# Opening of a macaron layer on eight cores: two tiles of sums evicted by ScalarE, gate rows and weights requested behind tiles of x, eight further homes for sums

## The chip, the cores and the metric

One Trainium2 chip (trn2), all 8 of its cores. Every core computes one of the 8 sequences of the batch (2048 tokens of width 1024) with the same weights, and no core waits for another. The metric is the device time in microseconds of the slowest core. The kernel is written instruction by instruction: each engine has its own program, and all order between engines is in semaphores.

## The reference, cut to what matters

```python
x = x + 0.5 * ffn(layernorm(x), ...)
x = x + attention(layernorm(x), ...)
x = x + 0.5 * ffn(layernorm(x), ...)

def ffn(x, gate_w, w1, b1, w2, b2, sw1, sb1, sw2, sb2):
    top1 = argmax(softmax(x @ gate_w.T))                 # one of two experts for each token
    h = relu(masked_by(top1, x) @ w1 + b1)               # hidden width 4096
    routed = (h @ w2 + b2).sum(experts)
    shared = relu(x @ sw1 + sb1) @ sw2 + sb2             # hidden width 4096, every token
    return routed + shared
```

The change touches only the beginning of the first ffn: the layernorm of x, the choice of the expert, and the shared part over 1536 of its 4096 hidden columns (three slices of 512).

## The kernel before

Each engine runs four stages in turn: opening, routed 0, mixed, routed 1. The opening is what is edited. Its 2048 tokens are 16 tiles of 128 tokens, in four strips of 4 tiles.

**What is computed in the opening.** VectorE takes the statistics of each tile of x, normalises it to a bf16 row (`dve_norms`, L512: statistics at L517, L518 and L520, the inverse root at L477 to L497 once for a group of 2 or 4 tiles, the rows at L527) and computes the gate of each tile (`dve_gate`, L530: L532 and L536). TensorE turns the rows (`turn`, L652), ScalarE copies the turned tile out (`turned`, L716) into the strip `lnT`. `mm1(st)` (L670) makes the hidden values of a strip: 12 groups c of 8 matmuls, in PSUM banks 0 to 3, which ScalarE evicts with a Relu (L730). `mm2(st)` (L690) makes the sums of a strip: 8 output groups g (4 tiles of two halves each) of 12 matmuls, in PSUM banks 4 and 5 in turn, which VectorE copies out (`evict`, L756). SP stores a finished tile of sums to `x1pd` (L798).

**Orders written out by hand.** TensorE: turn(0) to turn(3), mm1(0) with turn(4) to turn(7) ahead of its groups c = 8 to 11, mm1(1) with turn(8) to turn(11) in the same places, mm2(0) with turn(12) to turn(15) ahead of its groups 4 to 7, the ranks for the sort (L634, L636), mm1(2), mm2(1), mm1(3), mm2(2), mm2(3). In mm2 a group g waits until group g - 2 has left its bank (L682). VectorE: norms of tiles 0 and 1, then 2 and 3, a wait for `s_small` (the gate rows and biases, L767), the halved biases that the first Relu needs (L768), the difference of the gate rows, gates of tiles 0 to 3, then norms and gates of tiles 4 to 7, 8 to 11, 12 to 15, and only then evict(0), the sort, evict(1) to evict(3). ScalarE: three DMA requests (biases, two gate rows gw of 512 KB each as broadcast), turned(0) to turned(3), relu(0), relu(1), turned(12) to turned(15), relu(2), relu(3).

**Queues.** SP asks for tiles 0 to 7 of x (512 KB each, L793), waits for a row of ids of POOL (L808), stores strip 0 of `lnT` (L803), asks for tiles 8 to 11, stores strip 1, asks for tiles 12 to 15, stores tiles 0 to 3 of sums, strip 2 of `lnT`, tiles 4 to 7 of sums, then issues the four DMA transposes of the sorted rows (L827), stores strip 3, and last the tiles 8 to 15 of sums. POOL asks for the shared weights `wsh(k, part)` (L842; slice k of 0 to 2, part 0 for mm1 and part 1 for mm2; 1024 KB in bf16 each, cast from f32): (0,0) at once, (1,0) after tile 2 of x, (2,0) after tile 4, all of part 1 after tile 7; then 16 scatters of rows, and the first routed weights (L889).

**Homes.** The sums of a tile wait in SBUF for their store in one of three homes (`X1P_HOME`, P1RING = 3), tile t in home t modulo 3, so tile t waits for the store of tile t - 3 (L753). x has a ring of eight places, tile t in place t modulo 8 (`xring`). In the routed stage VectorE accumulates in a region that lies over that ring and over the homes' neighbours, and it first waits for all stores (L1078); POOL waits for them too before it loads a row into one of the homes (L898 to L900). The routed stage's first matmul is at L961.

Of the kernel before, what the change touches and what calls it, by code (L numbers as in the profile page):

```python
# [15 lines left out]
D = 1024  # L16
# [215 lines left out]
def build():  # L232
# [32 lines left out]
    with es:  # L265
# [51 lines left out]
        s_p1st = [sem(f"s_p1st{k}") for k in range(P1RING)]  # L317
# [23 lines left out]
        s_oev = sem("s_oev")  # L341

# [59 lines left out]
        def xres(t):  # L402
            return vf(X1P_HOME[t % P1RING], D)
# [239 lines left out]
        def pe_open(t):  # L643
# [31 lines left out]
            def mm2(st):  # L675
                for j in range(4):
                    for h in range(2):
# [3 lines left out]
                        if g >= 2:  # L681
                            t.wait_ge(s_oev, g - 1)  # L682
# [25 lines left out]
        def act_open(s):  # L708
# [24 lines left out]
            for src, dst in ((b1h[:, :], b1raw[:, :]),  # L733
                             (gw[0:1, :].partition_broadcast(128), vf(WD, D)),
                             (gw[1:2, :].partition_broadcast(128), vf(AVR, D))):
                s.dma_start(out=dst, in_=src).then_inc(s_small, 16)
# [3 lines left out]
            relu(1)  # L740
            for tt in range(12, 16):
                turned(tt)
# [3 lines left out]
        def dve_open(v):  # L746
            def evict(st):
                for j in range(4):
                    tt = st * 4 + j
                    for h in range(2):  # L750
                        g = tt * 2 + h
                        if h == 0 and tt >= P1RING:
                            v.wait_ge(s_p1st[tt % P1RING], 16 * (tt // P1RING))  # L753
                        v.wait_ge(s_om2, g + 1)
                        half = xres(tt)[:, h * 512:(h + 1) * 512]
                        v.tensor_copy(half, bank(4 + g % 2)).then_inc(s_oev, 1)  # L756
# [31 lines left out]
        def sp_open(sy):  # L788
# [7 lines left out]
            def store_res(tt):  # L796
                sy.wait_ge(s_oev, 2 * tt + 2)
                sy.dma_start(out=x1pd[tt * 128:(tt + 1) * 128, :], in_=xres(tt)).then_inc(  # L798
                    s_p1st[tt % P1RING], 16)
# [33 lines left out]
        def pool_open(g):  # L833
# [12 lines left out]
            shared(0, 0)  # L846
# [7 lines left out]
            g.wait_ge(s_x[2], 16)  # L854
            shared(1, 0)
            g.wait_ge(s_x[4], 16)
# [5 lines left out]
            for k in range(NSH):  # L862
# [29 lines left out]
        def pool_routed(g, f):  # L892
            nq = len(SLICES[f])

            if f == 0:
                g.wait_ge(s_om2, 32)
                pool_slice(g, 0, 1)
                for k in range(P1RING):  # L898
                    g.wait_ge(s_p1st[k], 16 * len(range(k, 16, P1RING)))
# [27 lines left out]
        def pe_routed(t, f):  # L927
# [94 lines left out]
            if f == 0:  # L1022
                t.wait_ge(s_orelu, 48)
                t.wait_ge(s_oev, 32)
# [49 lines left out]
        def dve_routed(v, f):  # L1074
            regs = expert_regs(v, edv)
            nq = len(SLICES[f])
            if f == 0:
                for k in range(P1RING):  # L1078
                    v.wait_ge(s_p1st[k], 16 * len(range(k, 16, P1RING)))
# [230 lines left out]
        def pool_mixed(g):  # L1310
# [16 lines left out]
            def tile_shared(tt):  # L1327
                g.wait_ge(s_p1st[tt % P1RING], 16 * (tt // P1RING + 1))
# [423 lines left out]
```

## Time and profile before

| | us |
|---|---|
| median of 3 runs | 2647.39 |
| lowest and highest | 2645.81, 2868.98 |
| the profiled execution | 2643.97 |
| its span, first to last instruction, slowest core (core 4) | 2642.3 |
| spans of the 8 cores | 2622.6 to 2642.3 |
| granted TensorE clock of core 4, mean over the span | 0.962 |

| engine of core 4 | busy us | share |
|---|---|---|
| TensorE (matmul) | 2394.8 | 91% |
| VectorE | 1127.0 | 43% |
| ScalarE | 824.8 | 31% |
| GpSimd | 187.2 | 7% |

The profile is of one execution; all times within it count from the first instruction. Its own time, 2643.97, is the one to which differences worked out from its rows belong. The opening ends where the first matmul of the routed stage starts, at 244.68 us. In the profile PE is TensorE, DVE VectorE, ACT ScalarE, POOL GpSimd and SP SyncE; a q behind the name means the DMA requests that this engine issues. `big` is the one SBUF buffer in which nearly everything lies, `ps` is PSUM.

### The profile page before, as it was taken

What the parts mean: (1) busy time and instruction counts of PE and PEld (TensorE: products, weight loads), DVE (VectorE), ACT (ScalarE), POOL (GpSimd) and SP (SyncE); (2) the same over time, 40 slices, a digit from 0 to 9 for tenths busy, and PEclk for the clock granted to TensorE, in tenths of its full rate; (3) what the DMA queues carried; (4) which work ended last, traced back from release to release, by engine and by line L of the source; (5) the groups of instructions that cost most, each with busy time, mean ns of one, the idle gap of its engine ahead of it and who ended that gap; (6) DMA issues with size and microseconds to landing.
All of it is one profiled execution on the core that took longest, in us unless ns stands there. A gap on an engine that the chain in (4) does not pass through costs nothing.

```text
span 2642.3 us, 41293 instructions; the slowest of 8 cores (2622.6 to 2642.3 us)
## 1 busy us (share of the span) xinstructions
PE 2394.8 (91%) x12097; PEld 1050.1 (40%) x12338; DVE 1127.0 (43%) x1998; ACT 824.8 (31%) x1521; POOL 187.2 (7%) x260
## 2 busy tenths in 40 slices
PE   5698999999988698989989999998879999979997
PEld 2343555555443222323323333333334455535554
DVE  6511555555573334434344334243224434444334
ACT  2220121112110066666656666640011121111211
POOL 0020000000001111001000000001200000010002
PEclk9899999999899899999999999999989999989999
DMA  9387244444489746145153322305940333363333
GB/s 203 111 188 163 37 71 69 71 68 71 72 213 179 160 103 142 53 112 124 33 124 84 65 80 49 108 37 141 213 83 1 64 69 72 74 156 81 65 65 128
DMA packets 158115, 264.05 MB, mean 100 GB/s; under 512 B 110686, under 2 KB 110686, under 8 KB 146017
## 3 DMA queue, kind: packets, MB, share of 16 engines
q0 software_dynamic: 33120, 169.96, 30.8%
q1 hardware_dynamic: 124370, 90.34, 13.2%
q8 instruction: 130, 2.13, 0.3%
q10 hardware_dynamic: 432, 1.10, 0.1%
q14 instruction: 63, 0.52, 0.1%
HBM read 259.13 MB, written 71.44 MB: 125 GB/s over the span
## 4 chain that ended last, share of the span: by engine, by line
PE 73%; DMA 9%; DVE 7%; issue 5%; SPq 3%; ACT 2%; DVEq 0%; POOL 0%; ACTq 0%; POOLq 0%
PE ps L961 22%; PE ps L998 21%; PE ps L1483 7%; PE ps L1472 7%; PE ps L1426 4%; PE ps L1442 4%; PE ps L690 2%; DMA big<-x 2%; PE ps L1509 2%; PE ps L1500 2%; ACT big L1531 2%; DMA big<-restd,tab 2%; SPq L827 2%; SPq L1301 1%; DMA x1bd<-big 1%
## 5 line engine op out<-in xcount | busy, mean ns | idle before, releaser
L961 PE MATMUL ps<-big 128*128 128x512 bf16 (+1 forms) x3421 | 787.0, 333 | 28.9 <-DMA big<-xs 24.2
L998 PE MATMUL ps<-big 128*128 (+1 forms) x2603 | 776.5, 379 | 25.7 <-DVE big L1154 18.0
L1531 ACT ACTIVATE big<-ps 128x1024 bf16<-128x1024 f32 x512 | 519.6, 1020 | 450.4 <-PE ps L1428 450.2
L1154 DVE TENSOR_TENSOR big<-ps,big 128x512 f32<-128x512 f32 x488 | 334.1, 690 | 433.9 <-PE ps L998 433.5
L961 PEld LDWEIGHTS ps<-big 128*128 (+1 forms) x3456 | 334.4, 98 | 398.2 <-issue 55.7
L1071 ACT ACTIVATE big<-ps,b1p 128x512 bf16<-128x512 f32 (+1 forms) x256 | 155.4, 632 | 917.4 <-PE ps L961 917.4
L998 PEld LDWEIGHTS ps<-big 128*128 128x128 bf16 x2688 | 262.6, 98 | 244.8 <-issue 56.9
L1472 PE MATMUL ps<-big 128*128 128x512 bf16 x1235 | 304.0, 391 | 52.3 <-DVE big L1585 15.4
L1483 PE MATMUL ps<-big 128*128 128x512 bf16 x1237 | 301.5, 389 | 36.5 <-DVE big L1596 17.0
L1575 DVE TENSOR_SCALAR big<-ps,b1raw 128x512 bf16<-128x512 f32 x160 | 118.9, 750 | 230.0 <-PE ps L1472 228.6
L1472 PEld LDWEIGHTS ps<-big 128*128 128x128 bf16 x1280 | 118.6, 100 | 226.5 <-issue 109.3
L1483 PEld LDWEIGHTS ps<-big 128*128 128x128 bf16 x1280 | 119.1, 99 | 208.5 <-issue 87.3
L1071 ACT ACTIVATE big<-ps,b1half 128x256 bf16<-128x256 f32 (+1 forms) x176 | 90.2, 526 | 288.1 <-PE ps L961 270.1
L1426 PE MATMUL ps<-big 64*128 64x512 bf16 x512 | 162.8, 387 | 6.5 <-ACT big L1531 1.9
L1428 PE MATMUL ps<-big 64*128 64x512 bf16 x512 | 163.3, 388 | 0.0
L1442 PE MATMUL ps<-big 128*64 128x512 bf16 x1024 | 160.9, 394 | 1.2 <-DVE big L1558 1.2
L1585 DVE SCALAR_TENSOR_TENSOR big<-ps,big 128x512 f32<-128x512 f32 x64 | 43.9, 690 | 270.0 <-PE ps L1483 242.5
L1150 DVE SCALAR_TENSOR_TENSOR big<-ps,half,big 128x512 f32<-128x512 f32 x124 | 91.2, 749 | 90.2 <-PE ps L998 88.8
L690 PE MATMUL ps<-big 128*128 128x512 bf16 x375 | 87.3, 390 | 21.3 <-DVE big L756 20.8
L1531 ACT ACTIVATION_READ_ACCUMULATOR big<-ps 128x1 f32 x512 | 101.6, 198 | 0.0
L889 POOL DMA_DIRECT2D big<-wr x64 | 34.3, 558 | 904.8 <-PE ps L998 764.7
L670 PE MATMUL ps<-big 128*128 128x512 bf16 x375 | 86.9, 388 | 1.8 <-ACT big L716 1.3
(146 smaller groups left out, 1184.1 us busy)
## 6 DMA issues: line engine op xcount, KB each, us to landing
big<-wr POOLq DMA_DIRECT2D x64, 1024.0 KB, 18.2
big<-wsh POOLq DMA_DIRECT2D x12, 1024.0 KB, 16.9
big<-x SPq DMA_DIRECT2D x16, 512.0 KB, 21.5
x1pd<-big SPq DMA_DIRECT2D x16, 512.0 KB, 3.6
r1s<-big SPq DMA_DIRECT2D x16, 512.0 KB, 9.5
big<-x POOLq DMA_DIRECT2D x16, 512.0 KB, 4.2
big<-x1pd POOLq DMA_DIRECT2D x16, 512.0 KB, 5.5
x1bd<-big POOLq DMA_DIRECT2D x16, 512.0 KB, 5.3
```

The lines of the kernel that those rows point to most:

```text
L690: ins = t.matmul(bank(4 + g % 2), big[:, ho: ho + 128], big[:, wo: wo + 512], start=(c == 0), stop=(c == 11))
L961: ins = t.matmul(bank(2 * (hc % 2) + n % 2)[:, 0:w], lhsT, xsT(kc, o, w), start=(kc == 0), stop=(kc == 7))
L998: ins = t.matmul(bank(4 + g % 4), rh(n, hc, j * 128, 128), rhs, start=(hc == 0), stop=(hc == 3))
L1071: s.activation(rh(n, hc, 0, w), bank(2 * (hc % 2) + n % 2)[:, 0:w], AF.Relu, bias=bias, scale=0.5).then_inc(s_rrelu, 1)
L1154: ins = v.tensor_add(half_row, out, half_row)
L1426: t.matmul(bank(2 * h), low[0:64, jl * 128:jl * 128 + 128], N[0:64, h * 512:(h + 1) * 512], start=True, stop=True)
L1428: t.matmul(bank(2 * h + 1), high[64:128, jh * 128:jh * 128 + 128], N[64:128, h * 512:(h + 1) * 512], start=True, stop=True).then_inc(s_sc, 1)
L1442: ins = t.matmul(bank(4 + h)[par * 64:par * 64 + 64, :], qsb(i)[:, a * 64:a * 64 + 64], big[:, eo + par * 512: eo + par * 512 + 512], star ...
L1472: ins = t.matmul(out, w1m_at(kc, c), vb(STRIP, 4096)[:, kc * 512:(kc + 1) * 512], start=(kc == 0), stop=(kc == 7))
L1483: ins = t.matmul(out, mh(c, j * 128, 128), big[:, wo: wo + 512], start=(c == 0), stop=(c == NCM - 1))
L1531: s.activation(big[:, eo: eo + 1024], ps[:, h * 1024:(h + 1) * 1024], AF.Exp, scale=SCALE, accum_out=zacc[:, zo:zo + 1]).then_inc(s_exp, 1)
L1575: ins = v.tensor_scalar(out=mh(c, 0, 512), in0=out, scalar1=b1raw[:, CM0 + c:CM0 + c + 1], scalar2=0.0, op0=ALU.add, op1=ALU.max)
```

## The change

Three things are edited, all in the opening.

1. **Evictions.** ScalarE copies the four output groups of tiles 0 and 1 out of PSUM (`outputs`, new, after relu(1) and ahead of turned(12)), with a semaphore of their own, `s_oea`. VectorE's evict(0) begins with tile 2. TensorE's groups 2 to 5 wait for ScalarE, from group 6 on for VectorE.
2. **Requests.** POOL asks for wsh(0,0) after tile 0 of x (before: at once), for (1,0) after tile 3 (tile 2), for (2,0) after tile 5 (tile 4), for (0,1) after tile 7 as before, and for (1,1) and (2,1) after tile 11 (tile 7). ScalarE asks for the two gate rows after tile 2 (before: at once).
3. **Homes.** Tiles 8 to 15 of sums go into the eight places of x's ring instead of the three homes, with a store semaphore each, and wait for no store. The waits for stores (`p1_stored`) are adapted.

```diff
         def xres(t):
-            return vf(X1P_HOME[t % P1RING], D)
+            return vf(X1P_HOME[t % P1RING], D) if t < 8 else xring(t)
+        def p1st(t):
+            return s_p1st[t % P1RING if t < 8 else P1RING + t - 8]
+        def p1_stored(eng, t):
+            eng.wait_ge(p1st(t), 16 * (t // P1RING + 1) if t < 8 else 16)
...
-                        if g >= 2:
-                            t.wait_ge(s_oev, g - 1)
+                        if 2 <= g < 6:
+                            t.wait_ge(s_oea, g - 1)
+                        elif g >= 6:
+                            t.wait_ge(s_oev, g - 5)
...
-            for src, dst in ((b1h[:, :], b1raw[:, :]),
-                             (gw[0:1, :].partition_broadcast(128), vf(WD, D)),
-                             (gw[1:2, :].partition_broadcast(128), vf(AVR, D))):
-                s.dma_start(out=dst, in_=src).then_inc(s_small, 16)
+            def outputs(tt):
+                for h in range(2):
+                    g = 2 * tt + h
+                    s.wait_ge(s_om2, g + 1)
+                    s.copy(xres(tt)[:, h * 512:(h + 1) * 512], bank(4 + g % 2)).then_inc(s_oea, 1)
+            s.dma_start(out=b1raw[:, :], in_=b1h[:, :]).then_inc(s_small, 16)
+            s.wait_ge(s_x[2], 16)
+            for src, dst in ((gw[0:1, :], vf(WD, D)), (gw[1:2, :], vf(AVR, D))):
+                s.dma_start(out=dst, in_=src.partition_broadcast(128)).then_inc(s_small, 16)
...
             relu(1)
+            outputs(0)
+            outputs(1)
             for tt in range(12, 16):
                 turned(tt)
...
-                for j in range(4):
+                for j in range(2 if st == 0 else 0, 4):
...
-                        if h == 0 and tt >= P1RING:
-                            v.wait_ge(s_p1st[tt % P1RING], 16 * (tt // P1RING))
+                        if h == 0 and P1RING <= tt < 8:
+                            p1_stored(v, tt - P1RING)
...
-            shared(0, 0)
...
-            g.wait_ge(s_x[2], 16)
+            g.wait_ge(s_x[0], 16)
+            shared(0, 0)
+            g.wait_ge(s_x[3], 16)
             shared(1, 0)
-            g.wait_ge(s_x[4], 16)
+            g.wait_ge(s_x[5], 16)
             shared(2, 0)
...
             g.wait_ge(s_x[7], 16)
-            for k in range(NSH):
+            shared(0, 1)
+            g.wait_ge(s_x[3], 32)
+            for k in range(1, NSH):
                 shared(k, 1)
...
-                for k in range(P1RING):
-                    g.wait_ge(s_p1st[k], 16 * len(range(k, 16, P1RING)))
+                p1_stored(g, 5)
...
-                for k in range(P1RING):
-                    v.wait_ge(s_p1st[k], 16 * len(range(k, 16, P1RING)))
+                for tt in range(5, 16):
+                    p1_stored(v, tt)
```

The rest of the diff renumbers counts: SP's stores wait for `s_oea` for tiles 0 and 1, TensorE's last wait for evictions is 28 instead of 32.

## Rows read from the trace of the kernel before

**Rows 1.** The page: busy time by engine; TensorE's busy tenths in 40 equal slices

```profile
PE 2394.8 (91%) x12097; PEld 1050.1 (40%) x12338; DVE 1127.0 (43%) x1998; ACT 824.8 (31%) x1521; POOL 187.2 (7%) x260
...
PE   5698999999988698989989999998879999979997
```

**Rows 2.** Timeline, TensorE: start, duration, instruction, in brackets idle before it and releaser

```profile
33.06 15.71 PE L670 MATMUL ps<-big 128*128 128x512 bf16 x63 [1.31 <-ACT big L716]
...
50.03 0.61 PE L652 MATMUL ps<-ident,big 128*128 128x128 bf16 x8 [1.26 <-DVE big L527]
...
81.23 1.01 PE L652 MATMUL ps<-ident,big 128*128 128x128 bf16 x8 [8.53 <-DVE big L527]
...
82.04 3.06 PE L670 MATMUL ps<-big 128*128 128x512 bf16 x8
...
109.05 6.63 PE L690 MATMUL ps<-big 128*128 128x512 bf16 x24 [12.26 <-DVE big L756]
...
219.72 23.15 PE L690 MATMUL ps<-big 128*128 128x512 bf16 x94 [8.57 <-DVE big L756]
...
244.68 16.90 PE L961 MATMUL ps<-big 128*128 128x512 bf16 x81 [1.81 <-issue]
```

**Rows 3.** Windows: stretch, length, busy by engine; granted clock, DMA share, GB/s

```profile
78.00:80.00 2.00, 0.00 (x0) 0.00 (x0) 1.26 (x8) 0.00 (x0) 0.00 (x0) 0.50 1.03 371
...
84.00:86.00 2.00, 2.00 (x15) 1.08 (x14) 1.78 (x6) 0.80 (x2) 0.00 (x0) 0.90 0.05 20
```

**Rows 4.** Chain of waits that ended last, by time: start, duration, what

```profile
2.46 20.49 DMA big<-x
...
44.00 30.80 DMA big<-x
...
171.05 23.86 SPq L827
...
212.02 6.59 DMA x1pd<-big
```

**Rows 5.** Timeline, VectorE: biases halved, tile 4's statistics, tile 8's, first eviction

```profile
30.27 0.20 DVE L768 TENSOR_SCALAR b1half<-b1raw 128x96 f32<-128x96 f32 x1
...
39.23 0.68 DVE L517 BATCH_NORM_STATS2 bnst<-big 128x6 f32<-128x512 f32 x1
...
57.95 0.68 DVE L517 BATCH_NORM_STATS2 bnst<-big 128x6 f32<-128x512 f32 x1
...
108.22 1.28 DVE L756 COPY big<-ps 128x512 f32<-128x512 f32 x2
```

**Rows 6.** Timeline, POOL's requests; DMA issues: count, KB each, us to landing

```profile
20.74 0.58 POOL L842 DMA_DIRECT2D big<-wsh  x1 [17.73 <-DMA big<-x]
...
24.82 0.53 POOL L842 DMA_DIRECT2D big<-wsh  x1 [3.50 <-DMA big<-x]
...
42.00 1.61 POOL L842 DMA_DIRECT2D big<-wsh  x3 [16.25 <-DMA big<-x]
...
big<-gw ACTq DMA_DIRECT2D x1, 512.0 KB, 19.7
...
big<-wsh POOLq DMA_DIRECT2D x1, 1024.0 KB, 16.5
...
x1pd<-big SPq DMA_DIRECT2D x16, 512.0 KB, 3.6
```

**Rows 7.** Timeline: mm2(1) at full clock; ScalarE's copy of a turned tile

```profile
148.82 20.88 PE L690 MATMUL ps<-big 128*128 128x512 bf16 x94
...
50.73 1.01 ACT L716 COPY big<-ps 128x1024 bf16<-128x1024 bf16 x1 [1.17 <-PE ps L652]
```

**Rows 8.** Timeline: tile 11's eviction; POOL behind all stores; first routed eviction

```profile
218.77 1.29 DVE L756 COPY big<-ps 128x512 f32<-128x512 f32 x2 [12.01 <-DMA x1pd<-big]
...
256.26 0.55 POOL L900 DMA_DIRECT2D big<-b2r  x1 [10.72 <-issue]
...
262.88 0.69 DVE L1156 COPY big<-ps 128x512 f32<-128x512 f32 x1 [19.21 <-PE ps L998]
```

More of the change, by code:

```diff
@@ L316, in build @@
         s_x = [sem(f"s_x{k}") for k in range(8)]
-        s_p1st = [sem(f"s_p1st{k}") for k in range(P1RING)]
+        s_p1st = [sem(f"s_p1st{k}") for k in range(P1RING + 8)]
         s_lnTst = [sem(f"s_lnTst{k}") for k in range(2)]
@@ L341, in build @@
         s_oev = sem("s_oev")
+        s_oea = sem("s_oea")
         s_w1r = [[sem(f"s_w1r{f}{k}") for k in range(2)] for f in range(2)]
@@ L796, in store_res @@
             def store_res(tt):
-                sy.wait_ge(s_oev, 2 * tt + 2)
+                if tt < 2:
+                    sy.wait_ge(s_oea, 2 * tt + 2)
+                else:
+                    sy.wait_ge(s_oev, 2 * tt - 2)
                 sy.dma_start(out=x1pd[tt * 128:(tt + 1) * 128, :], in_=xres(tt)).then_inc(
-                    s_p1st[tt % P1RING], 16)
+                    p1st(tt), 16)
             def store_lnT(st):
@@ L1023, in pe_routed @@
                 t.wait_ge(s_orelu, 48)
-                t.wait_ge(s_oev, 32)
+                t.wait_ge(s_oev, 28)
                 t.wait_ge(s_lnT, 16)
@@ L1327, in tile_shared @@
             def tile_shared(tt):
-                g.wait_ge(s_p1st[tt % P1RING], 16 * (tt // P1RING + 1))
+                p1_stored(g, tt)
                 g.wait_ge(s_tld[tt % 3], t_landed(tt, 0))
```

## The prediction

> **What bounds the kernel now.** I read the page's busy shares first [rows 1]: TensorE works 91% of the span, no other engine over 43%, so time can only be won where TensorE stands still or runs at its low clock. The reader is to see that PE's first four slices (66 us each) read 5, 6, 9 and 8 where most read 9: the first 245 us, the part that the change edits. Then I read TensorE's timeline of the opening for the entries with idle time ahead of them [rows 2]. After its start at 33.06 us it stands still four times before the routed stage begins at 244.68: 1.26 us before turn(4), 8.53 before turn(8), 12.26 before the third output group of mm2(0), 8.57 before mm2(3). Each time the bracket names who releases it.
>
> Third, the windows around such a stall [rows 3]: TensorE stopped at 72.7, from 78 to 80 the granted clock is 0.50 (1.2 of 2.4 GHz), and it is still there when work comes back (8 matmuls in 3.06 us [rows 2]). Fourth, the chain of waits [rows 4], which says why the releaser was late: tiles of x that took 20.5 and 30.8 us, SP's issue of the transposes, and a store that was queued behind them. Last, VectorE's timeline and DMA issues, for the terms below.
>
> **The change, part by part.**
>
> *Stall of 8.53 us (turn(8)).* Tile 11 of x landed at 44.00 + 30.80 = 74.80 [rows 4] because three loads of 1024 KB (wsh, part 1) are asked for at the same moment, 42.00 [rows 6]. The change asks for two of the three only after tile 11. While shared weights are in flight, x moves about 90 KB/us: tiles 5 to 7 from 24.8 to 41.9, 3 x 512 / 17.1 [rows 6]; weights about 100 KB/us: two loads, asked for at 20.74 and 24.82, the second landed at 24.82 + 16.5 = 41.3, 2048 / 20.6 [rows 6]. x alone: tile 3 at 22.95 [rows 4], tile 4 at 24.8 [rows 6], 512 / 1.9 = 270 KB/us. From 40 us on the rest of wsh(2,0) (some 300 KB) and one load (1024 KB) take 13 us; q1 moves 13 x 90 = 1200 KB of its 3072 (one store of lnT, 1024 KB, and four tiles) in them, and the rest at 270 in 7 us: tile 11 at 60. VectorE comes to these tiles at about 57, as before (57.95 [rows 5]), and reads tile 11 4.5 us later, at 61.5. Its rows are then ready 10.8 us after it began (39.23 to 50.03 [rows 5, 2]), at 68, while TensorE comes to turn(8) at 72.7: 8.53 us go, with 4 to 5 us to spare. The low clock after it goes too: 8 matmuls in 3.06 us against 8 x 0.22 = 1.8 (94 recorded of 96 in 20.88 us), 8 transposes in 1.01 against 0.61 [rows 2, 7], together 1.6 us.
>
> *Stall of 12.26 us (mm2(0)).* PSUM banks 4 and 5 are evicted by VectorE, which is in norms and gates of tiles 12 to 15 until 108.22 [rows 5]. Now ScalarE takes groups 0 to 3. Its work ahead is relu(1), whose copies keep pace with TensorE, and behind it wait turned(12) to turned(15), which TensorE asks for only from group 4 on, so nothing is queued past its time. A ScalarE copy of 128x512 f32 from PSUM to f32 is not in the trace; the nearest rows are VectorE's of that shape, 0.69 us [rows 8], and ScalarE's own of twice the width, 1.01 [rows 7]; either is inside the 20.88 / 8 = 2.6 us between two groups [rows 7]. I price it at 0; its cover is that spacing, and without it each of the four copies would cost its 0.7 to 1.0 us. What is late next: group 6 needs VectorE's first eviction. VectorE's chain of norms and gates over four tiles is 18.7 us (39.23 to 57.95 [rows 5]), 14.2 of them after the statistics of the first three (1.5 us each, that is from the fourth tile's landing on): it starts at about 76. Tile 15 comes with the second store of lnT and tiles 12 to 14 on q1, 3072 KB asked for at 57 to 60, beside 2048 KB of weights asked for at 60: weights 2048 / 100 = 20.5 us, until 80.5; q1 moves 90 x 20.5 = 1850 in them and the rest at 270 in 4.5, so tile 15 at 85 and VectorE free at 99.2. mm2(0) starts at 72.7 + 8.8 (four groups of mm1 with their transposes, 8 x 0.22 + 0.45 each) = 81.5, and group 6 is asked for at 81.5 + 6 x 2.6 + 2 x 0.5 = 98.1: it waits 1.1 us. So 12.26 - 1.1 = 11.2 go, and 24 matmuls no longer take 6.63 but 24 x 0.22 = 5.3 [rows 2, 7]: 1.3 more.
>
> *Stall of 8.57 us (mm2(3)).* Tile 11 takes the home of tile 8, whose store SP issues only at 212.02, behind 40 us of transposes (23.86 for the first) [rows 4]; VectorE waits 12.01 for it [rows 8]. With a home of its own each, tiles 8 to 15 wait for no store. 8.57 us go, and the low clock after it: 23.15 us for the eight groups against 20.88 [rows 2, 7], 2.3. The waits that replace it: VectorE must not accumulate in the routed stage before tiles 5 to 15 are stored. Before, the last store, issued behind the last eviction (243.7), let POOL go on at 256.26, and VectorE's first routed copy was at 262.88 [rows 8]; both move by the same amount, so 6.6 us of cover stay.
>
> *Gate rows and first weights behind x.* POOL asks for wsh(0,0) after tile 0, ScalarE for gw after tile 2. A store of 512 KB with little beside it takes 3.6 us [rows 6]: tile 0 lands at about 4.7, tile 1 1.9 later at 6.6, then at 90 KB/us tile 2 at 12 (20.7 before [rows 6]) and tile 3 at 18 (22.95). Norms of tiles 2 and 3 end 7.3 us later (22.95 to 30.27 [rows 4, 5]), at 25.3, and mm1(0) starts at 28 instead of 33.06. But VectorE stands before s_small there. gw now starts at 12; its two loads took until 2.0 + 19.7 = 21.7 beside x and weights [rows 6], so 12 + 19.7 = 31.7 at the dearest; with x and gw at equal shares it would land with tile 4, about 25. I take 29.5: near the dear row, since three queues are again in flight, less 2 us for the moment between two weight loads. So gates(0), and with them turn(4), come 0.8 us sooner, between 1.4 later and 4.8 sooner. mm1(0) reaches c = 8 after 15.7 us (33.06 to 48.8), at 43.7, and waits for turn(4) until 49.2: 5.5 us, enough for the clock to fall as in [rows 3], 1.6 us. Net a loss of 0.8. wsh(1,0) (needed at 36.7) and wsh(2,0) (needed at 49) land at about 33 and 43. Behind POOL's new waits stand the iotas (tile 5, about 28), for whose rows SP waits ahead of its store of lnT at 28, and the cast of ids (tile 11, about 60), which only the sort at 105 needs; behind ScalarE's wait for tile 2 stands its first copy, which is wanted at 13. All three cost nothing while x runs as above.
>
> *Sum.* 8.5 + 11.2 + 8.6 = 28.3; clock 1.6 + 1.3 + 2.3 = 5.2; opening -0.8: 32.7 us. The profiled execution took 2643.97 (span 2642.3 and 1.7 around it), 3.4 under the median shown of 2647.39. 2643.97 - 32.7 = 2611.3, as a median 2614.7. Nothing behind the opening is tied to absolute time: cores don't wait for each other, and later loads are asked for by TensorE's progress.
>
> **The rivals.**
> A. *More than forecast.* If gw lands by 25.5, gates start 4.8 us sooner, turn(4) comes at 45.2, TensorE idles 1.5 there and keeps its clock: the opening gives 4.8 instead of -0.8. But group 6 then asks at 92.5 and waits for VectorE until 99.2, so this alone gives nothing; it pays only if tile 15 lands by 78 and the weights too, against 85 and 80.5 above and about 84 for all bytes before. Then 29.4 + 5.2 + 4.8 = 39.4 go: 2608. 0.12.
> B. *The bytes bind.* DMA was at full share at 78 to 80 us and nearly still from 84 on [rows 3], and the change removes no byte; it only moves wsh(1,1) and wsh(2,1) from 42 to 60. The matmul that needs the last of them is at 83, 2.5 us after they land by the sum. If they land 8 us later, mm2(0) starts near 91.4 as before, and only 12.26 + 1.3 + 8.57 + 2.3 = 24.4 us go: 2623. Against it: all traffic before ended by 84, so 8 us more would need idle DMA somewhere, as while POOL and SP wait for tiles 5, 7 and 11. The Trainium skill (DMA: Bandwidth & Descriptors, Issuing engines are not separate DMA queues) says that transfers from all engines' queues run on the same 16 DMA engines and interleave, so that asking from another queue or at another moment gives no bandwidth. By that rule the last byte still lands near 84, and whichever of tile 15 and wsh(2,1) is last decides: weights last at 84 cost 1 us, as tile 15 at 85 does. 0.22.
> C. *One stall is replaced by another.* Tile 15 lands 8 us later than 85, or tile 11 after 70, so that TensorE waits for VectorE again; the gain falls to about 25: 2622. 0.06.
> D. *Slower.* Eight stores (4 MB) now pile up behind the transposes, and the weights of slice 1 are asked for at the end of mm2(3). If they land late, VectorE's first accumulation and, four PSUM banks on, TensorE stop. The routed stage starts at 212 now, its first copy at 230; the last store would have to land at 230 + 33 = 263 to eat the gain, 52 us after its issue where it took 12.5 [rows 8]. 0.03.
>
> **How the numbers follow.** Forecast 0.57 (A 0.12, B 0.22, C 0.06, D 0.03), with its own range 2610 to 2619. The range 2605 to 2626 takes in A, B and C and leaves out D and the tails. 2% is 53 us, about what a measurement of this kernel can tell from no change; all stalls and clock losses of the opening together are under 45, so faster by over 2% has 0.01, slower 0.02, within 2% 0.97.
>
> **What would show it.** In TensorE's timeline of the changed kernel the idle entries ahead of turn(8), the third group of mm2(0) and mm2(3) are gone or under 2 us; ahead of turn(4) stands one of 4 to 7 us with half clock behind it (A: under 2); the first routed matmul is near 212 (A 205, B 220). Idle ahead of an L690 matmul in mm2(0), ended by a DMA of wsh, would show B; ended by VectorE's L756, C. An accumulation that waits for an x1pd store would show D. The prediction is wrong if gw lands much after 31 us, since everything on VectorE hangs on it, or if tile 11 lands after 66.

## The result, and the profile after

The changed kernel is faster, by less than was forecast. Its median is 2628.36 us over 10 executions, against 2649.77 for the kernel before over 10. The predicted 2614.7 was 13.7 us too low, and the time lies 2.4 us above the range's end of 2626. Three of the ten executions on each side took 2868 us or more (in the changed kernel with a granted clock of 0.82 to 0.85 on the cores of one die), so the gain is read from the other seven, whose medians are 2647.39 before and 2624.05 after. The ratio of these is 0.9912, with a 95% interval of 0.9897 to 0.9928: 23.3 us, where 32.7 were forecast. These 9.4 us are what the account below has to explain. The profiled execution took 2622.07 us against 2643.97 before, 21.9 less.

The page of the changed kernel (core 1, the slowest; busy time by engine, then TensorE's busy tenths in 40 slices), which answers to [rows 1]:

```profile
PE 2407.2 (92%) x12338; PEld 1049.3 (40%) x12338; DVE 1124.1 (43%) x1994; ACT 825.8 (32%) x1525; POOL 189.3 (7%) x260
PE   5999999999997798989999999998789999979997
```

The first four slices read 5, 9, 9, 9 where they read 5, 6, 9, 8. ScalarE has four instructions more and VectorE four fewer: the evictions that moved. What is still in slice 1 stands in TensorE's timeline of core 4, the core whose rows the prediction used (start, duration, instruction, in brackets the idle time before it and what ended it), which answers to [rows 2]:

```profile
28.69 15.39 PE L678 MATMUL ps<-big 128*128 128x512 bf16 x63 [1.31 <-ACT big L726]
...
54.35 1.01 PE L660 MATMUL ps<-ident,big 128*128 128x128 bf16 x8 [10.27 <-DVE big L535]
55.58 3.19 PE L678 MATMUL ps<-big 128*128 128x512 bf16 x7 [0.22 <-issue]
...
79.06 0.61 PE L660 MATMUL ps<-ident,big 128*128 128x128 bf16 x8
...
87.76 10.52 PE L700 MATMUL ps<-big 128*128 128x512 bf16 x47
...
105.75 2.75 PE L700 MATMUL ps<-big 128*128 128x512 bf16 x12 [0.95 <-DVE big L774]
...
217.38 16.90 PE L984 MATMUL ps<-big 128*128 128x512 bf16 x81 [1.81 <-issue]
```

The 8.53 us ahead of turn(8) are gone (79.06 carries no bracket), of the 12.26 in mm2(0) 0.95 are left, the 8.57 in mm2(3) are gone, and so are the slow matmuls behind each. The 1.26 us ahead of turn(4) have become 10.27, with slow matmuls behind them (7 in 3.19 us). The first routed matmul is at 217.38 instead of 244.68. On this core all of the time lost against the forecast is in one place: why did turn(4) come at 54.35 when 49.2 was forecast? VectorE's timeline of the same core answers to [rows 5]:

```profile
34.58 0.21 DVE L786 TENSOR_SCALAR b1half<-b1raw 128x96 f32<-128x96 f32 x1 [8.60 <-DMA big<-gw]
...
85.84 0.69 DVE L525 BATCH_NORM_STATS2 bnst<-big 128x6 f32<-128x512 f32 x1 [4.77 <-DMA big<-x]
...
104.92 1.28 DVE L774 COPY big<-ps 128x512 f32<-128x512 f32 x2
```

VectorE had finished the norms of tiles 0 to 3 and stood 8.60 us before the gate rows. The second line is the first of the last four tiles, tile 12: VectorE was through with tile 11 at 81.1, waited 4.77 us for tile 12, and then needed 19.1 us for the four until its first eviction. The chain of waits of core 4 shows the same (start, duration, what):

```profile
1.99 9.80 DMA big<-x
11.86 0.34 ACTq L752
12.23 22.26 DMA big<-gw
```

Tile 2 landed at 11.8 and released ScalarE's request. The prediction had 12, but by two errors that cancel: tile 0 landed at 7.9 and not at 4.7, and tiles 1 and 2 then took 3.9 us and not 7.3. The two loads of the gate rows took until 34.5. On the eight cores turn(4) has 8.28 to 11.52 us of idle time before it.

The slowest core is another one now (the view of the cores: span, mean granted clock):

```profile
core 0: 2608.3 us, clock 0.968
core 1: 2620.5 us, clock 0.964
core 2: 2601.9 us, clock 0.968
core 3: 2613.1 us, clock 0.968
core 4: 2611.5 us, clock 0.966
core 5: 2597.3 us, clock 0.968
core 6: 2604.7 us, clock 0.970
core 7: 2615.2 us, clock 0.966
```

In nine executions core 1 or 3 is the slowest seven times, and core 0 or 2 the other two. TensorE's timeline of core 3 holds a kind of idle time that the prediction did not speak of:

```profile
133.87 2.10 PE L700 MATMUL ps<-big 128*128 128x512 bf16 x9
136.93 0.38 PE L700 MATMUL ps<-big 128*128 128x512 bf16 x1 [0.96 <-issue]
139.11 0.38 PE L700 MATMUL ps<-big 128*128 128x512 bf16 x1 [1.81 <-issue]
141.31 0.58 PE L700 MATMUL ps<-big 128*128 128x512 bf16 x1 [1.82 <-issue]
143.48 6.82 PE L700 MATMUL ps<-big 128*128 128x512 bf16 x22 [1.58 <-issue]
```

These are the first matmuls of mm2(1). Each bracket says "issue": TensorE waited for no semaphore that the profile shows. The four sum to 6.2 us. On this core POOL issues its 16 indirect DMAs (L892, which scatter the rows of x to their experts) from 119.98 to 138.69, 1.24 us apart.

Core 0 has next to no "issue" idle, and yet it comes to the routed stage at 224.46, as late as core 1 (224.03). It lost its time at the same place in another form: TensorE waited 4.75 us for VectorE's copy, which started at 141.12, although the first of the two groups that it copies was done at about 134 and the second at 137.

```profile
141.96 18.54 PE L700 MATMUL ps<-big 128*128 128x512 bf16 x72 [4.75 <-DVE big L774]
```

### The profile page after: what moved, and what is told of

Its sections match the earlier page's. It is cut to its first block, busy times and chain, and to the rows that moved or that the text cites. A ratio compares the mean times of both kernels' runs of the same rounds, so it can differ in the third digit from the quotient of the medians.

```text
span 2620.5 us, 41535 instructions; the slowest of 8 cores (2597.3 to 2620.5 us)
## 1 busy us (share of the span) xinstructions
PE 2407.2 (92%) x12338; PEld 1049.3 (40%) x12338; DVE 1124.1 (43%) x1994; ACT 825.8 (32%) x1525; POOL 189.3 (7%) x260
## 3 DMA queue, kind: packets, MB, share of 16 engines
q1 hardware_dynamic: 124370, 90.34, 13.5%
q8 instruction: 130, 2.13, 0.3%
## 4 chain that ended last, share of the span: by engine, by line
PE 77%; DMA 8%; DVE 7%; issue 5%; ACT 2%; SPq 1%; DVEq 0%; POOL 0%; ACTq 0%; POOLq 0%
PE ps L984 22%; PE ps L1021 21%; PE ps L1506 7%; PE ps L1495 7%; PE ps L1449 4%; PE ps L1465 4%; PE ps L700 3%; PE ps L678 3%; PE ps L1532 2%; PE ps L1523 2%; DMA big<-restd,tab 2%; ACT big L1554 2%; SPq L1324 1%; DMA x1bd<-big 1%; DMA big<-gw 1%
## 5 line engine op out<-in xcount | busy, mean ns | idle before, releaser
L1021 PE MATMUL ps<-big 128*128 (+1 forms) x2688 | 794.2, 379 | 21.8 <-DVE big L1177 19.0
L984 PE MATMUL ps<-big 128*128 128x512 bf16 (+1 forms) x3456 | 789.9, 333 | 26.2 <-DMA big<-xs 24.3
L1495 PE MATMUL ps<-big 128*128 128x512 bf16 x1280 | 307.8, 390 | 51.2 <-DVE big L1608 17.9
L1506 PE MATMUL ps<-big 128*128 128x512 bf16 x1280 | 304.2, 388 | 33.2 <-DVE big L1619 17.5
L700 PE MATMUL ps<-big 128*128 128x512 bf16 x384 | 86.7, 385 | 6.3 <-issue 6.3
L678 PE MATMUL ps<-big 128*128 128x512 bf16 x384 | 89.3, 393 | 1.3 <-ACT big L726 1.3
## 6 DMA issues: line engine op xcount, KB each, us to landing
big<-wr POOLq DMA_DIRECT2D x64, 1024.0 KB, 18.4
```

Of the source, the lines that this page charges most:

```text
L678: ins = t.matmul(bank(g % 4), big[:, wo + kc * 512: wo + kc * 512 + 128], lnT(st)[:, kc * 512:(kc + 1) * 512], start=(kc == 0), stop=(kc = ...
L700: ins = t.matmul(bank(4 + g % 2), big[:, ho: ho + 128], big[:, wo: wo + 512], start=(c == 0), stop=(c == 11))
L984: ins = t.matmul(bank(2 * (hc % 2) + n % 2)[:, 0:w], lhsT, xsT(kc, o, w), start=(kc == 0), stop=(kc == 7))
L1021: ins = t.matmul(bank(4 + g % 4), rh(n, hc, j * 128, 128), rhs, start=(hc == 0), stop=(hc == 3))
L1495: ins = t.matmul(out, w1m_at(kc, c), vb(STRIP, 4096)[:, kc * 512:(kc + 1) * 512], start=(kc == 0), stop=(kc == 7))
L1506: ins = t.matmul(out, mh(c, j * 128, 128), big[:, wo: wo + 512], start=(c == 0), stop=(c == NCM - 1))
```

## The experiments

One number per core serves for all runs: the start of the routed stage, that is, of the first matmul after the opening. Nothing before it waits for another core, and it isn't blurred by what later stages do. Each row is one execution. The same kernel, executed again, differs in its mean start by 3.1 us (the changed kernel and e11) and by 0.8 (e1 and e10), so smaller differences say nothing. The table has the mean and the latest of the eight cores, and the sum of the "issue" idle in mm2(1) on the core with most of it; time lost by waiting for a VectorE or ScalarE that was itself late is not in that sum:

| run | mean start | latest start | issue idle, most |
|---|---|---|---|
| before | 244.5 | 249.3 | 6.7 |
| changed | 219.9 | 227.7 | 6.3 |
| e5 homes alone | 236.2 | 241.8 | 5.8 |
| e3 ScalarE alone | 228.7 | 238.1 | 10.6 |
| e4 requests alone | 236.6 | 244.6 | 9.9 |
| e1 gate rows at once | 213.6 | 218.8 | 5.4 |
| e7 one scatter in flight | 216.8 | 225.0 | 0 |
| e8 = e1 + e7 | 210.9 | 213.9 | 0 |
| e9 = e1, two scatters in flight | 210.7 | 211.7 | 0 |
| e10 = e1 again | 214.4 | 220.1 | 6.7 |
| e11 changed again | 223.0 | 232.6 | 12.5 |
| e12 = e9, weights after tile 9 | 209.9 | 212.1 | 0 |

**e1: the gate rows asked for at once.** My theory was that the request behind tile 2 costs the 5 us that were missing on core 4. The rival was that the bytes are the limit, so that an earlier request only moves the wait elsewhere.

```diff
             s.dma_start(out=b1raw[:, :], in_=b1h[:, :]).then_inc(s_small, 16)
-            s.wait_ge(s_x[2], 16)
             for src, dst in ((gw[0:1, :], vf(WD, D)), (gw[1:2, :], vf(AVR, D))):
```

> The changed kernel with one part undone: the two gate rows are asked for at once, as in the kernel before, the rest stays. Theory 1 (the step that failed is the gate rows': they landed at 32.1 to 34.9 us, VectorE's whole chain stood 8 to 9.6 us for them, and TensorE 8 to 11.5 us ahead of turn(4)): the rows land by 24, the halved biases come at the end of VectorE's norms (25 to 28) with under 2 us of wait, turn(4) starts at 46 to 49 instead of 52 to 56, idle ahead of it under 4 us; the first routed matmul, 219.9 us in the mean of the cores, comes 3 to 8 us sooner (not all of it, since tile 15 of x is bound by the bytes ahead of it). Theory 2 (all transfers are late, the gate rows only stand for them: tiles 4 to 7 of x bind): the biases come sooner, but statistics of tiles 4 to 7 wait for x, turn(4) stays past 51 and the routed stage starts within 2 us of 219.9.

TensorE's timeline of its core 4:

```profile
30.35 16.84 PE L678 MATMUL ps<-big 128*128 128x512 bf16 x63 [1.31 <-ACT big L726]
47.33 0.61 PE L660 MATMUL ps<-ident,big 128*128 128x128 bf16 x8
...
81.27 8.79 PE L700 MATMUL ps<-big 128*128 128x512 bf16 x39 [0.85 <-DMA big<-wsh]
```

and VectorE's:

```profile
80.43 0.69 DVE L525 BATCH_NORM_STATS2 bnst<-big 128x6 f32<-128x512 f32 x1 [1.89 <-DMA big<-x]
...
95.04 0.68 DVE L773 COPY big<-ps 128x512 f32<-128x512 f32 x1
```

turn(4) is at 47.33, with no idle before it (at most 1.34 us on any core) and no slow transposes (8 in 0.61 us). The biases are halved at 27.6 to 30.3 with no wait. The routed stage starts 6.3 us sooner on the mean of eight cores, 8.9 on the latest. So the request behind tile 2 is the fault. And something else shows: the 80.43 is the last of the four tiles, tile 15, and the other three need no wait, where the changed kernel still stood for tile 12 at 85.8. VectorE's first eviction comes at 95.04 instead of 104.92. An earlier gates(0) moves the requests for tiles 8 to 15 forward as well, since they follow from it. A new wait for wsh in mm2(0), 0.6 to 2.4 us on seven cores, is the price that the bytes ask. Its executions took 2612.11 and 2617.42, against 2634.7 to 2647.4 before.

**e2 and e5: the eight homes alone.** The kernel before, with only this:

```diff
         def xres(t):
-            return vf(X1P_HOME[t % P1RING], D)
+            return vf(X1P_HOME[t % P1RING], D) if t < 8 else xring(t)
```

(and the semaphores that go with it).

> The kernel before with one part of the change alone: eight further homes for sums. Theory 1 (the parts add up core by core, and the stall they remove was not there on every core): the idle of 4.8 to 8.6 us ahead of mm2(3) goes on cores 0, 2, 4, 5, 6 and 7, with the low clock after it; cores 1 and 3, which had no such idle, gain nothing; mean start of the routed stage 244.5 - 7 = 237.5 (236 to 240). Theory 2 (the stores that now pile up behind the transposes cost something): VectorE's first accumulation waits, start of the routed copies later than 18 us behind the first routed matmul.

The granted clock of this execution was 0.86 to 0.88 on all cores, where others have 0.96 to 0.97, and so its times tell nothing; that no core has idle time ahead of mm2(3) can still be read from it. e5 is the same kernel again.

> The same kernel as with the homes alone, once more, since the granted clock was low on all cores through most of that execution (0.86 to 0.88). Theory 1: no core has an idle time ahead of mm2(3), mean start of the routed stage 236 to 240 against 244.5 before. Theory 2 (the stores behind the transposes hold up the routed stage): VectorE's first routed copy comes later than 18.5 us after the first routed matmul.

TensorE's timeline of e5's core 4:

```profile
80.65 1.01 PE L660 MATMUL ps<-ident,big 128*128 128x128 bf16 x8 [9.96 <-DVE big L535]
...
108.47 8.19 PE L698 MATMUL ps<-big 128*128 128x512 bf16 x24 [12.38 <-DVE big L769]
...
191.23 41.60 PE L698 MATMUL ps<-big 128*128 128x512 bf16 x188
```

The two early stalls are as before, and the last one is gone: 41.60 us of matmuls in one piece (mm2(2) and mm2(3)). The gain is 10.0 us on this core (its routed stage starts at 234.65), where 8.57 + 2.3 = 10.9 were priced, but 8.3 on the mean of eight: cores 1 and 3 had a third stall of 0.8 us and none before, and they gain 1.0 and -2.3. Core 7 gains 17.5, but 4.2 of these are a shorter stall ahead of turn(8), which this change doesn't touch; such differences come and go from one execution to the next.

**e3: ScalarE's evictions alone.** The kernel before, with `outputs(0)` and `outputs(1)` and their semaphore.

```diff
             relu(1)
+            outputs(0)
+            outputs(1)
             for tt in range(12, 16):
                 turned(tt)
```

> The kernel before with one part of the change alone: ScalarE evicts the four groups of tiles 0 and 1. Theory 1: the idle of 11 to 12.3 us ahead of the third group of mm2(0) goes, with 1.4 us of low clock; ahead of mm2(3) the idle stays as it was; mean start of the routed stage 244.5 - 13.5 = 231 (229 to 233). Theory 2 (VectorE is the bound of this stretch, whoever evicts): the idle moves to group 6 of mm2(0) or to the sort, and 4 us or less are won.

TensorE's timeline of its core 4:

```profile
77.69 1.01 PE L660 MATMUL ps<-ident,big 128*128 128x128 bf16 x8 [7.35 <-DVE big L535]
...
105.52 2.75 PE L700 MATMUL ps<-big 128*128 128x512 bf16 x12 [0.70 <-DVE big L773]
...
199.27 22.94 PE L700 MATMUL ps<-big 128*128 128x512 bf16 x94 [4.66 <-DVE big L773]
```

The stall in mm2(0) is gone (0.70 left), and the ones of the other two parts stay, shorter. The mean gain is 15.8 us against 13.5 expected. The copies themselves cost nothing: in the changed kernel each takes 0.58 us, below the 0.7 to 1.0 that was priced, and waits for its matmuls (ScalarE's timeline, changed kernel, core 4):

```profile
90.60 0.58 ACT L747 COPY big<-ps 128x512 f32<-128x512 f32 x1 [1.90 <-PE ps L700]
```

**e4: the requests alone.** The kernel before, with POOL's and ScalarE's requests in the new order.

```diff
-            shared(0, 0)
...
+            g.wait_ge(s_x[0], 16)
+            shared(0, 0)
+            g.wait_ge(s_x[3], 16)
             shared(1, 0)
...
-            for k in range(NSH):
+            shared(0, 1)
+            g.wait_ge(s_x[3], 32)
+            for k in range(1, NSH):
```

> The kernel before with one part of the change alone: the order of requests (gate rows behind tile 2 of x, weights behind tiles 0, 3, 5, 7 and 11). Theory 1: the idle of 5 to 10 us ahead of turn(8) goes, one of 8 to 11 us ahead of turn(4) comes, VectorE is free for its first eviction at 103 to 106 instead of 105 to 110, so the third group of mm2(0) starts about 3 us sooner and that is all that is won: mean start of the routed stage 241 to 243. Theory 2 (the order of requests wins what the prediction said of it alone, 8.5 + 1.6 - 0.8 = 9.3): 235 to 236.

TensorE's timeline of its core 4:

```profile
99.66 7.39 PE L698 MATMUL ps<-big 128*128 128x512 bf16 x24 [8.59 <-DVE big L770]
...
208.26 23.23 PE L698 MATMUL ps<-big 128*128 128x512 bf16 x94 [5.77 <-DVE big L770]
```

The mean start moved by 7.9 us, more than I had expected of my own theory (1.5 to 3.5) and near what the prediction had priced for this part alone (9.3). The reason is in the first line: without ScalarE's help the third group of mm2(0) starts at 98 to 103 on the eight cores, where it was 105 to 110. Tiles 8 to 11 come sooner, and so VectorE is at its first eviction 7.6 us sooner on the mean; I had held it at 103 to 106. Ahead of turn(4) stand 8.6 to 11.5 us on every core, so this wait belongs to the requests and not to the other two parts.

The three parts alone give 8.3 + 15.8 + 7.9 = 32.0 us on the mean of eight cores; together they give 24.6 (21.5 by e11). They overlap: e4 and e3 both shorten the wait behind VectorE's gates, and the third stall is already shorter in both (4.66 and 5.77 for 8.57 on core 4), so that the homes have less to take. The new wait ahead of turn(4) is in e4's number and in the whole alike. No pair of parts was built, so this split is argued.

**e6: the same rows by plain DMAs.** What is the "issue" idle in mm2(1)? Theory: the 16 indirect scatters, sent at 1.24 us intervals, keep TensorE from its next instructions. Rival: it belongs to TensorE's program or to the traffic in general.

```diff
-                g.indirect_dma_start(out=xs1[:, :], ..., in_=row1(tt), ...)
+                g.dma_start(out=xs1[tt * 128:(tt + 1) * 128, :], in_=row1(tt)).then_inc(s_scat, 16)
```

> The changed kernel, in which the 16 scatters of rows are 16 plain DMAs of the same rows from the same queue, row to row, so the rows are not sorted by expert and the output is not the reference's. Open is what TensorE's idle of 2 to 7 us without a releaser is (cores 0 to 3, at 130 to 145 us, while POOL scatters). Theory A (its instructions come late because the indirect requests load the DMA engines or the memory): these idle times vanish on cores 0 to 3, and the routed stage starts on cores 1 and 3 at 213 to 220 instead of 224 and 227.7. Theory B (it belongs to that place in TensorE's program, whatever POOL does): the idle of 2 to 7 us stays.

TensorE's timeline of its core 3, for the same stretch in which the changed kernel stopped four times:

```profile
130.27 20.88 PE L700 MATMUL ps<-big 128*128 128x512 bf16 x96
...
171.71 41.60 PE L700 MATMUL ps<-big 128*128 128x512 bf16 x192
```

No stop, on any core (0 to 0.2 us), and the routed stage starts at 213.4 to 215.8 on cores 0 to 3, where it was 221.3 to 227.7. (Cores 6 and 7 had a granted clock of 0.81 from 120 us on and start at 248 and 251.) So the stops don't belong to that place in TensorE's program. Whether it is the indirect form that does the harm is not settled by e6: the plain DMAs are sent 0.57 us apart and had all landed on core 3 by 130.8, just as mm2(1) began, so no such transfer was in flight where the stops had been. That plain DMAs in flight at that place do no harm was not tested.

**e7 and e8: one scatter in flight.** Each scatter waits until the one before has landed (e8: and the gate rows at once).

```diff
             for tt in range(16):
+                if tt >= 1:
+                    g.wait_ge(s_scat, 16 * tt)
```

> The changed kernel with one wait more: each scatter of rows is asked for only when the one before it has landed. Theory A (scatters in quick order starve TensorE's instructions): the idle without a releaser in mm2(1) falls from 2 to 7 us to under 2 on cores 0 to 3, the scatters take 45 to 60 us instead of 20, the transposes end before 210 and are hidden; cores 1 and 3, the slowest in 6 of 9 executions, gain 3 to 7 us, and the median 3 to 6 (ratio to before 0.987 to 0.990 where the changed kernel had 0.991). Theory B: no core gains; if the transposes end after 215, the routed stage starts later, and 5 us or more are lost.

> The changed kernel with gate rows asked for at once and with the paced scatters. Theory A: both gains add up: mean start of the routed stage 211 to 213 where gate rows at once alone had 213.6, cores 1 and 3 at 212 to 215 instead of 218.5 and 218.8; ratio to before 0.984 to 0.988. Theory B (pacing brings nothing or the later transposes now bind, since TensorE comes to the routed stage 6 us sooner): start at 214 or later, ratio 0.989 or above.

The "issue" idle in mm2(1) is 0 on all cores and the routed stage starts at 216.8 and 210.9 on average, yet nothing is won: ratios 1.0009 (0.9952 to 1.0065) and 0.9976 (0.9927 to 1.0024). Both missed what had been expected of them (0.987 to 0.990, and 0.984 to 0.988). SP's queue and then TensorE's timeline of e7's core 4:

```profile
176.12 74.51 SPq L848 DMA_TRANSPOSE big<-xs  x4
```

```profile
253.22 4.87 PE L986 MATMUL ps<-big 128*128 128x512 bf16 x18 [22.30 <-DMA big<-xs]
```

The scatters end late, so the transposes of the sorted rows start at 176 instead of 155, and SP is at them for 74.5 us instead of 42.6 (the same core of the changed kernel). TensorE is early at the routed stage and then waits 13.6 to 36 us for rows. That the transposes are so slow because they now meet the loads of weights is argued, not shown.

**e9: the gate rows at once, two scatters in flight.** With two semaphores in turn, scatter tt waits for scatter tt - 2.

```diff
+                if tt >= 2:
+                    g.wait_ge(s_scat[tt % 2], 16 * (tt // 2))
```

> The changed kernel with gate rows asked for at once and with scatters paced less: each waits for the one before the last, so two are in flight. Theory A (the number of scatters in flight is what starves TensorE's instructions, and the later transposes were what the full pacing lost): scatters take 28 to 35 us instead of 20, idle without a releaser is under 2 us on every core, the transposes end before 200, no idle behind the first routed matmul; mean start of the routed stage 211 to 213, cores 1 and 3 at 212 to 215 instead of 218.5; median 2 to 6 us under gate rows at once alone. Theory B (two in flight starve them as the free order does): idle of 2 to 7 us stays on cores 0 to 3, start within 1 us of 213.6.

POOL's timeline of its core 4, then SP's queue:

```profile
116.32 0.97 POOL L894 DMA_INDIRECT xs<-big,pos  x1 [1.19 <-DMA xs<-big,pos]
```

```profile
148.91 44.36 SPq L848 DMA_TRANSPOSE big<-xs  x4
```

TensorE's timeline of core 7, the last to start:

```profile
126.80 20.88 PE L700 MATMUL ps<-big 128*128 128x512 bf16 x96
...
211.67 0.59 PE L987 MATMUL ps<-big 128*128 128x512 bf16 x2 [1.82 <-issue]
```

The scatters take 28 us in all, SP is through with the transposes at 193.3, before TensorE needs the first rows, and the "issue" idle is 0 on all eight cores, which start within 2.8 us of each other (208.9 to 211.7). Indirect scatters as such are thus harmless at this pace. The free order differs in two things that come together, more than two in flight and a shorter interval, and which of them does the harm was not separated. The ratio is 0.9870 (0.9851 to 0.9890), the median 2610.03. This version beats both kernels.

**e10, e11, e12: on the same chip as e9.** e10 is e1 and e11 the changed kernel, both again; e12 is e9 with `shared(1, 1)` already after tile 9, against the wait for wsh.

> The changed kernel with gate rows asked for at once, once more, for its interval on one chip with the others. Theory 1: mean start of the routed stage 213 to 215, 5 to 7 us ahead of the changed kernel's; ratio to before 0.987 to 0.990, 4 to 7 us under the changed kernel. Theory 2 (the time of the slowest core doesn't follow the mean start): the same ratio as the changed kernel within 0.001.

> The changed kernel itself, for comparison on the same chip: mean start of the routed stage 219 to 221, gate rows land at 32 to 35 us, idle of 8 to 11.5 us ahead of turn(4) on every core, cores 1 and 3 the last of the eight to come to the routed stage; ratio to before 0.990 to 0.993.

> Gate rows at once, two scatters in flight, and weights (1,1) asked for after tile 9 of x instead of tile 11. With gate rows at once mm2(0) waits 1.2 to 2.4 us for weights on half of the cores. Theory 1 (the order of requests has room): this wait goes and tile 11 still lands in time, mean start of the routed stage 0.5 to 1.5 us ahead of the version without it. Theory 2 (the bytes bind, what is won at the weights is lost at x): TensorE waits at turn(8) or for VectorE in mm2(0) instead, start within 0.5 us or later.

TensorE's timeline of e10's core 7:

```profile
131.42 0.38 PE L700 MATMUL ps<-big 128*128 128x512 bf16 x1 [2.55 <-issue]
```

| run | ratio to before | interval | its executions, us |
|---|---|---|---|
| e11 changed | 0.9916 | 0.9883 to 0.9949 | 2617.8 to 2625.5 |
| e10 gate rows at once | 0.9892 | 0.9876 to 0.9908 | 2612.9 to 2617.9 |
| e9 and two in flight | 0.9870 | 0.9851 to 0.9890 | 2608.5 to 2610.0 |
| e12 and weights earlier | 0.9870 | 0.9846 to 0.9894 | 2608.3 to 2610.6 |

The order is the expected one. The intervals of neighbours overlap, but the executions of e9 (four) and e10 (six) don't. On this chip, e10's "issue" idle is on cores 4 to 7 and not on 0 to 3, and in all six executions the slowest core is one of 4 to 7. In e11 cores 2 and 3 have 12.5 and 9.1 us, and cores 4 to 7 have 2.7 to 7.1; its last two cores are 2 and 3, where I had expected 1 and 3. e12 takes the wait for wsh away, and waits for VectorE stay (1.4 and 2.1 us on two cores, 0.6 to 1.6 on five in e9); its mean start is 0.8 us ahead of e9's, which is inside what the same kernel differs by, and its ratio is the same.

## Why the prediction missed, point by point

- *Opening: gate rows.* This is the step that failed: "I take 29.5", with "31.7 at the dearest". VectorE had them at 32.1 to 36.4. The prediction itself had named this as its sign of being wrong. The working had x at 90 KB/us beside weights from the start, so that tile 3 would land and wsh(1,0) be asked for at 18, and a moment of 2 us between two weight loads. POOL's requests on core 4 of the changed kernel (timeline) show another order:

```profile
7.99 0.72 POOL L863 DMA_DIRECT2D big<-wsh  x1 [5.47 <-DMA big<-x]
13.58 0.57 POOL L863 DMA_DIRECT2D big<-wsh  x1 [4.87 <-DMA big<-x]
32.01 0.53 POOL L863 DMA_DIRECT2D big<-wsh  x1 [17.87 <-DMA big<-x]
```

  The second is the landing of tile 3, at 13.5: wsh(1,0) was asked for 1.4 us after the gate rows and not 6, and so two loads of weights lay behind one another in POOL's queue, with no moment between them. Tiles 4 and 5 took 18.4 us (13.58 to 32.01), 1024 / 18.4 = 56 KB/us where I had 90. The queues of core 4 from 16 to 28 us (packets, MB, share of the engines' time) show how the bytes were split; q0 is POOL's with the weights, q1 SP's with x, q10 ScalarE's with the gate rows:

```profile
q0 software_dynamic: 190, 1.43, 70.2%
q1 hardware_dynamic: 188, 0.69, 17.7%
q10 hardware_dynamic: 177, 0.66, 16.3%
```

  Each queue moved nearly the same number of packets, but one of weights has about 7.5 KB and one of the others 3.7, so weights got half of the bytes and x and the gate rows a quarter each; the other seven cores show the same. My 90 KB/us for x came from a stretch (24.8 to 41.9 before) in which the gate rows had landed and only two queues were at work. The Trainium skill (DMA: Bandwidth & Descriptors, Queues, rings and completion order) says that each DMA engine takes turns between the queues that have work, packet by packet. The trace agrees, by the equal numbers of what the profile counts as packets. The gate rows' 1024 KB took 22.3 us, where the dear row of [rows 6] has 19.7. That row was thus no upper bound: 2.6 us over it, and the 2 us that I had taken off it besides, are nearly all of the 5.0 from 29.5 to 34.5. VectorE stood there for 8.60 us, turn(4) came at 54.35 instead of 49.2, and the routed stage of core 4 at 217.38 instead of 212.0: the whole miss on that core is this 5.4. e1 showed the cause by taking it away.
- *Rival A's sentence "this alone gives nothing".* Wrong too. It took VectorE's end, 99.2, as fixed by tile 15's landing at 85. e1 gave 6.3 us on the mean: the requests for the later tiles follow from the gates, so with them tile 15 and VectorE's first eviction moved forward (to 80.4 and 95.0 on core 4).
- *Stall ahead of turn(8), 8.5 + 1.6.* Gone on all cores. That its removal depends on the requests is shown by e3 (7.35 left) and e5 (9.96 left).
- *Stall in mm2(0), 11.2 + 1.3.* It went, on all cores, and e3 shows that ScalarE's evictions take it. That 0.95 us are left on core 4 where 1.1 were predicted is luck, not working. The sum had VectorE wait for tile 15 alone, until 85, and evict from 99.2, while TensorE asks at 98.1. In the trace VectorE waited for tile 12, until 85.84, and all four tiles came behind it (19.1 us and not 14.2), since their requests went out at 65 and not at 57 to 60; it evicts from 104.92, and TensorE asked at 104.8. Both sides came about 6 us late for the same reason, the opening. On the other seven cores nothing is left to wait for.
- *Stall in mm2(3), 8.6 + 2.3.* Right on core 4 and near it on cores 5 to 7 (6.4 to 8.5 us of idle time), but 5.7 and 4.8 on cores 0 and 2, and 0.8 and none on cores 1 and 3. The terms were read on core 4, the slowest, and I took them for all. Before the change cores 1 and 3 had stood still in mm2(1) for 6.7 and 6.2 us with "issue" ahead, and were so late at mm2(3) that the store of tile 8 was out in time. Ahead of turn(8), too, they had stood 5.4 and 5.8 us and not 8.5. Their gain is 241.80 - 224.03 = 17.8 and 239.57 - 227.65 = 11.9 us, where cores 4 to 7 gained 27.3 to 31.7. This is the second miss, of size: the time is that of the slowest core, and the slowest is no longer one with the whole gain. The latest start moved by 249.3 - 227.7 = 21.7 us, against 27.3 on core 4.
- *Together.* 32.7 - 5.4 leaves 27.3, which is core 4's gain in the opening. The remaining 4 us to the measured 23.3 are a balance of two terms that the forecast did not have. By the spans core 4 itself gained 30.8 us (2642.3 to 2611.5), so 3.5 more behind the opening, but from slowest core to slowest core only 21.8 (2642.3 to 2620.5) were gained. In all nine executions here, and in all six of e10, the slowest core is one of the four that lose time in mm2(1) in the profile of that kernel; how much of the time this is was not split further, since the stages after the opening differ by core and execution as well (the wait of TensorE for the second part's transposed rows was 17.8 us on core 5, 24.3 on core 1 and 29.7 on core 7).
- *Rivals.* B (bytes bind) would show as TensorE waiting for wsh in mm2(0); the changed kernel has no such wait. It is seen in small in e1 and e9, 0.5 to 2.4 us, once the gate rows are ahead. The last packet of x moved at 80.7 to 89.1 us on the eight cores, against 79.3 to 85.3 before; on core 4, with 89.1, no byte had moved from 61.4 to 65.0. C's mechanism (another stall takes the place) is near to what came, but ahead of turn(4), where the forecast itself had a wait of 5.5 us, and not where C had put it. D did not come: VectorE's first routed copy waited for TensorE alone, and nobody for a store of x1pd.

## What to carry to other kernels

A load that many steps hang on was better asked for first here, even though it slows the large tiles beside it: the gate rows are 1 MB beside 8 MB of x and 6 MB of weights in this opening, and asking for them behind three tiles gave TensorE a wait of 8 to 12 us. The dearest row of a transfer is no upper bound once other loads lie beside it, and a rate read while two queues were busy doesn't hold for three. And where the time is that of the slowest of eight cores, read each stall on all eight before adding it up: cores 1 and 3 had hardly any of one stall that core 4 lost 10.9 us by, because another had already made them late.

## What the runs showed of the hardware

TensorE can stand still, with no semaphore to wait for that the profile shows, while another engine sends indirect DMAs. Sixteen of them, 1.24 us apart, cost it up to 12.5 us on some cores, in pieces of up to 3.5 us, and other cores nothing; which cores it is differed between chips, and on one chip between e10 and e11. It is gone with at most two indirect ones in flight (e7, e8, e9, e12) and with plain DMAs, which had landed before that place (e6). Other engines are late there as well: one core of e3 and one of e4 lost 16.0 and 14.8 us in a single wait for ScalarE, core 0 of the changed kernel 4.75 us in one for VectorE. Some of this idle time ends 4 to 6.5 us after the last scatter has landed (e11's core 2, e3's core 3, e4's core 1). What is starved was not measured. The Trainium skill (Runtime: NRT & Kernel Launch, Instruction fetch mechanics) says that engines fetch their instructions by DMA, in blocks of 16 KiB, ahead of use, at a cost that is mostly hidden. The page of the changed kernel agrees with the form of it:

```profile
q8 instruction: 130, 2.13, 0.3%
```

that is, 130 packets of 2.13 MB, 16.4 KB each. It is tempting to say that such a fetch is held up behind the scatters, but the packets don't show it. On core 2 of e11, the core with the most "issue" idle (12.5 us, from 132 to 147), no packet of q8 moves between 113 and 156 us: what TensorE ran in between its stops was not being fetched then. The cause stays open.

Further, SP was at the same four transposes for 33.2 us when it began at 165 (changed kernel, core 3), 44.4 at 149 (e9, core 4) and 74.5 at 176 (e7, core 4): the time of a DMA transpose is no constant of its size.
